# Applying the norms, the residual, eps and b2 on other engines, and moving the Gram rows, in a fused graph-network and mixture-of-experts layer

**Trace summary.** The page is one execution under the profiler, slowest core; times in us unless marked ns, Lnnn a source line. Parts: engine busy times, 40 slices in busy tenths (PEclk is TensorE's granted clock), DMA queues, the critical chain, the costliest instruction groups (busy, mean ns, idle before and its releaser), DMA issues. The chain is left out here.

```text
span 1937.2 us, 33793 instructions
## 1 busy us (share of the span) xinstructions
PE 1690.1 (87%) x11751; PEld 1543.1 (80%) x11751; DVE 1340.6 (69%) x2919; ACT 905.9 (47%) x1519; POOL 756.0 (39%) x689
## 2 busy tenths in 40 slices
PE   6999988789999999999989999989899988588871
PEld 5887877679988998888878888888888887587861
DVE  3777777557777766778777777787777776356563
ACT  1554443335555554554544555444455544344540
POOL 2112211661102571333476122256632237474265
PEclk7999999989999999999999999999999998898996
DMA  6345442434435656534565444456645457698895
GB/s 204 135 159 192 146 136 71 147 104 146 138 110 191 211 168 204 177 129 159 189 239 198 165 158 161 154 180 220 216 162 178 127 180 260 246 306 293 306 374 188
DMA packets 189961, 359.69 MB, mean 186 GB/s; under 512 B 20528, under 2 KB 98272, under 8 KB 189664
## 3 DMA queue, kind: packets, MB, share of 16 engines
q1 hardware_dynamic: 164976, 290.37, 44.5%
q0 software_dynamic: 24576, 67.14, 10.2%
q10 hardware_dynamic: 240, 0.03, 0.0%
HBM read 344.88 MB, written 154.14 MB: 258 GB/s over the span
## 5 line engine op out<-in xcount | busy, mean ns | idle before, releaser
L1253 PE MATMUL O<-W_hi,act_hi 128*128 128x256 f32 x1024 | 303.3, 296 | 25.1 <-DVE act_lo L1081 24.6
L668 POOL DMA_INDIRECT late<-ys,slot x256 | 261.7, 1022 | 161.1 <-issue 86.4
L654 POOL DMA_INDIRECT xs<-late,slot x256 | 262.2, 1024 | 111.5 <-issue 75.7
L1081 DVE TENSOR_TENSOR act_lo<-y,act_hi 128x512 fp32r<-128x512 f32 x256 | 236.0, 922 | 86.7 <-ACT act_hi L764 84.9
L1254 PE MATMUL O<-W_lo,act_hi 128*128 128x256 f32 x1024 | 287.7, 281 | 0.0
L1255 PE MATMUL O<-W_hi,act_lo 128*128 128x256 f32 x1024 | 287.5, 281 | 0.0
L758 ACT ACTIVATE y<-y,cols 128x512 f32<-128x512 f32 x256 | 184.4, 720 | 193.8 <-DVE y L1076 192.7
L827 ACT ACTIVATE gelu<-F,b_of 128x256 f32<-128x256 f32 x340 | 142.8, 471 | 249.7 <-PE F L1255 198.0
L1253 PE MATMUL F<-bT_hi,w_in 128*128 128x256 f32 x680 | 213.9, 315 | 23.4 <-DMA w_in<-w1d 22.7
L1253 PE MATMUL A<-agg_hi,W_hi 128*128 128x512 f32 x512 | 213.9, 418 | 18.7 <-DVE y L1076 17.9
L1253 PEld LDWEIGHTS O<-W_hi,act_hi 128*128 128x128 f32 x1024 | 194.6, 190 | 36.2 <-DVE act_lo L1081 32.8
(11 more groups left out here) (166 smaller groups left out, 3994.4 us busy)
## 6 DMA issues: line engine op xcount, KB each, us to landing
w_in<-w1d SPq DMA_DIRECT2D x170, 512.0 KB
w_in<-w2d SPq DMA_DIRECT2D x170, 512.0 KB
xb<-xs SPq DMA_DIRECT2D x170, 256.0 KB, 3.5
ys<-late SPq DMA_DIRECT2D x170, 256.0 KB, 3.7
b_in<-b2d SPq DMA_DIRECT2D x170, 128.0 KB
x_in<-in_x_dram SPq DMA_DIRECT2D x32, 512.0 KB, 6.2
xn2d<-xn SPq DMA_DIRECT2D x32, 512.0 KB, 3.1
x2d<-x SPq DMA_DIRECT2D x32, 512.0 KB, 3.6
```

The lines of the kernel that those rows point to most:

```text
L654: pool.indirect_dma_start(xs_dram[c % 2], bass.IndirectOffsetOnAxis(ap=slot[:, c % 3, t, k:k + 1], axis=0), xst[:, g % 3, b, :], None).the ...
L668: pool.indirect_dma_start(yg[:, u % 4, k, :], None, ys_dram[c % 2], bass.IndirectOffsetOnAxis(ap=slot[:, c % 3, (g - g0) * GB + b, k:k + 1 ...
L1081: dve.tensor_tensor(act_lo[:, J(g, j) % NA, :], y[:, J(g, j) % NA, :], act_hi[:, J(g, j) % NA, :].bitcast(F32), ALU.subtract).then_inc(S[" ...
L1253: pe.matmul(dst, hi, m_hi, start=start, stop=False, skip_group_check=True)
```

**Timings so far.**

| what | value |
|---|---|
| time, median of 3 | 1950.8 us (1948.22 to 1951.44) |
| the profiled execution's own time | 1939.45 us |
| its span | 1937.2 us |
| PE busy | 1690.1 us, 87% |
| DVE busy | 1340.6 us, 69% |
| ACT busy | 905.9 us, 47% |
| POOL busy | 756.0 us, 39% |
| mean granted clock of PE, share of full speed | 0.958 |

**Reference program.**

```python
x = x + gnn(layernorm(x), adj)      # 128 graphs of 128 nodes, 256 features
x = x + moe(layernorm(x))           # 16384 tokens, 8 experts, top 2
# gnn: agg = eps * x + adj @ x;  h = silu(rmsnorm(agg @ W1 + b1) * rms_w);  out = h @ W2 + b2   (256 -> 1024 -> 256)
# moe: for the 2 chosen experts e: weight_e * (gelu(t @ w1[e] + eb1[e]) @ w2[e] + eb2[e])
```

**Modification.** Four things change.

- The two norms and the residual are applied by ACT, as `scale * x + bias` with the bias `-mean * rstd`, instead of by DVE; DVE makes that small bias (`down1` is new). The order of ACT's list changes with it.
- `eps * I` is added by DVE while it copies the transposed adjacency out of its bank, instead of by POOL on the loaded adjacency followed by a copy by ACT.
- `b2` is written by ACT into the two output banks ahead of the projection, whose products all add to it, instead of being added to `x_in` by POOL. Two products in the setup write these banks once.
- In bursts whose first rows are not turned ahead (18 of the 22), PE runs the hidden layer of the first expert block ahead of the Gram rows, and the sums of squares and what follows move back by one block.

```diff
+        def behind_block(it):
+
+            return burst(it) and not plan.turned_first(it)
...
-            def add_eps(g):
-                if g < 2:
-                    pool.wait_ge(S["epsI"], 1)
-                pool.wait_ge(S[f"adj{g % 2}"], 16 * uses(g, 2))
-                pool.tensor_tensor(adj_in[:, g % 2, :, :], adj_in[:, g % 2, :, :],
-                                   eps_ident[:, :].unsqueeze(1).broadcast_to([P, GB, N]), ALU.add).then_inc(S["eps"], 1)
...
-                if n < NG:
-                    if n + 1 < NG:
-                        add_eps(n + 1)
-                    pool.wait_ge(S["xn"], GB * (n + 1))
-                    if n == 0:
-                        pool.wait_ge(S["b2_row"], 16)
-                    pool.tensor_tensor(x_in[:, n % 3, :, :], x_in[:, n % 3, :, :],
-                                       b2_row[:, :].unsqueeze(1).broadcast_to([P, GB, D]), ALU.add).then_inc(S["xb"], 1)
...
+                def fill_bias():
+
+                    if g >= 1:
+                        act.wait_ge(S["x2"], 2 * g)
+                    else:
+                        act.wait_ge(S["b2_row"], 16)
+                        act.wait_ge(S["setup"], 1)
+                    for h in range(2):
+                        act.activation(O[h][:, :].rearrange("p (t d) -> p t d", t=2), b2_row[:, :].unsqueeze(1).broadcast_to([P, 2, D]),
+                                       ACT.Copy).then_inc(S["b2_fill"], 1)
+
+                def norm_rows():
+                    act.wait_ge(S["down1"], n + 1)
+                    if n >= 1:
+                        act.wait_ge(S["ss"], n)
+                    for t in range(GB):
+                        act.activation(xn[:, t, :], x_in[:, n % 3, t, :], ACT.Identity, scale=rstd[:, 0, t:t + 1],
+                                       bias=down1[:, t:t + 1]).then_inc(S["xn"], 1)
+
+                def norm_sums():
+                    act.wait_ge(S["updown"], 2 * (q + 1))
+                    if q >= 1:
+                        act.wait_ge(S["norm_out"], 16 * q)
+                        act.wait_ge(S["xT"], K(q - 1, KC - 1))
+                    for t in range(GB):
+                        act.activation(xn2[:, t, :], x2[:, t, :], ACT.Identity, scale=rstd[:, 1, t:t + 1],
+                                       bias=down[:, t:t + 1]).then_inc(S["xn2"], 1)
+
+                def residual():
+                    act.wait_ge(S["xn2"], GB * (q + 1))
+                    for t in range(GB):
+                        act.activation(x2[:, t, :], x2[:, t, :], ACT.Identity, scale=up[:, t:t + 1],
+                                       bias=down[:, t:t + 1]).then_inc(S["res"], 1)
...
                 if gnn:
                     silu(0)
                     high(0)
-                if nxt:
-                    act.wait_ge(S["adjT"], n + 1)
-                    if n >= 1:
-                        act.wait_ge(S["agg"], K(n - 1, KC - 1))
-                    act.activation(adjT[:, :, :].rearrange("p b n -> p (b n)"), X[0][:, :], ACT.Copy).then_inc(S["adj_sb"], 1)
-                if gnn:
+                    fill_bias()
                     silu(1)
                     high(1)
                 if prv:
-                    copy_xT(0)
+                    norm_sums()
                 if gnn:
                     silu(2)
                     high(2)
+                if prv:
+                    copy_xT(0)
                 if gnn:
                     silu(3)
                     high(3)
+                if nxt:
+                    norm_rows()
+                if gnn:
+                    silu(4)
+                    high(4)
                 if prv:
                     copy_xT(1)
-                if gnn:
-                    silu(4)
-                    high(4)
+                    residual()
+                if gnn:
                     silu(5)
                     high(5)
...
+            def shift_rows(n):
+
+                dve.wait_ge(S["pow1"], n + 1)
+                dve.scalar_tensor_tensor(out=down1[:, :], in0=mean_var[:, 0, :, 0], scalar=-1.0, in1=rstd[:, 0, :],
+                                         op0=ALU.mult, op1=ALU.mult).then_inc(S["down1"], 1)
+
+            def shift_sums(q):
+
+                dve.wait_ge(S["pow2"], q + 1)
+                dve.tensor_scalar(up[:, :], rstd[:, 1, :], 1.0, None, ALU.add).then_inc(S["updown"], 1)
+                dve.scalar_tensor_tensor(out=down[:, :], in0=mean_var[:, 1, :, 0], scalar=-1.0, in1=rstd[:, 1, :],
+                                         op0=ALU.mult, op1=ALU.mult).then_inc(S["updown"], 1)
...
+                if nxt:
+                    dve.wait_ge(S["adjT"], n + 1)
+                    if n >= 1:
+                        dve.wait_ge(S["agg"], K(n - 1, KC - 1))
+                    dve.tensor_tensor(adjT[:, :, :], X[0][:, :].rearrange("p (b n) -> p b n", b=GB),
+                                      eps_ident[:, :].unsqueeze(1).broadcast_to([P, GB, N]), ALU.add).then_inc(S["adj_sb"], 1)
+                if prv and burst(q):
+                    shift_sums(q)
+                if nxt and burst(q):
+                    shift_rows(n)
...
-                if prv:
-                    dve.wait_ge(S["pow2"], q + 1)
-                    if q >= 1:
-                        dve.wait_ge(S["norm_out"], 16 * q)
-                        dve.wait_ge(S["xT"], K(q - 1, KC - 1))
-                    for t in range(GB):
-                        dve.tensor_scalar(xn2[:, t, :], x2[:, t, :], mean_var[:, 1, t, 0:1], rstd[:, 1, t:t + 1],
-                                          ALU.subtract, ALU.mult).then_inc(S["xn2"], 1)
-
-                    dve.tensor_scalar(up[:, :], rstd[:, 1, :], 1.0, None, ALU.add).then_inc(S["updown"], 1)
-                    dve.scalar_tensor_tensor(out=down[:, :], in0=mean_var[:, 1, :, 0], scalar=-1.0, in1=rstd[:, 1, :],
-                                             op0=ALU.mult, op1=ALU.mult).then_inc(S["updown"], 1)
+                if prv and not burst(q):
+                    shift_sums(q)
+                if nxt and not burst(q):
+                    shift_rows(n)
                 if gnn:
                     scaled(3)
                     low(2)
-                if nxt:
-                    dve.wait_ge(S["pow1"], n + 1)
-                    if n >= 1:
-                        dve.wait_ge(S["ss"], n)
-                    for t in range(GB):
-                        dve.tensor_scalar(xn[:, t, :], x_in[:, n % 3, t, :], mean_var[:, 0, t, 0:1], rstd[:, 0, t:t + 1],
-                                          ALU.subtract, ALU.mult).then_inc(S["xn"], 1)
                 if gnn:
                     scaled(4)
                     low(3)
-                if prv:
-                    dve.wait_ge(S["updown"], 2 * (q + 1))
-                    dve.wait_ge(S["xn2"], GB * (q + 1))
-                    for t in range(GB):
-                        dve.tensor_scalar(x2[:, t, :], x2[:, t, :], up[:, t:t + 1], down[:, t:t + 1], ALU.mult, ALU.add).then_inc(S["res"], 1)
...
-                    if k == 1 and nxt and burst(it):
+                    if k == (2 if behind_block(it) else 1) and nxt and burst(it):
                         mean_squares(n)
...
                 def project(j):
                     pe.wait_ge(S["act_lo"], J(g, j))
                     if j == 0:
-                        if g >= 1:
-                            pe.wait_ge(S["x2"], 2 * g)
-                        else:
+                        pe.wait_ge(S["b2_fill"], 2 * (g + 1))
+                        if g == 0:
...
                             mm = three(O[h][:, t * D:(t + 1) * D], act_hi[:, a, ts], act_lo[:, a, ts], W2_hi[:, j, :], W2_lo[:, j, :],
-                                       j == 0 and t == 0, j == NJ - 1)
+                                       False, j == NJ - 1)
                     mm.then_inc(S["prj"], 1)
 
                 def adjacency():
-                    pe.wait_ge(S["eps"], n + 1)
+                    pe.wait_ge(S[f"adj{n % 2}"], 16 * uses(n, 2))
+                    if n == 0:
+                        pe.wait_ge(S["epsI"], 1)
...
                 if nxt:
-                    if burst(it):
+                    if burst(it) and not behind_block(it):
                         gram_rows(0)
                         gram_rows(1)
-                    else:
+                    elif not burst(it):
                         sum_squares()
                 for m in plan.turned_first(it)[1:]:
                     turn(m)
                 for k, m in enumerate(plan.at(plan.run, it)):
                     block_hidden(m)
+                    if k == 0 and nxt and behind_block(it):
+                        gram_rows(0)
+                        gram_rows(1)
                     for o in plan.outs_after(m):
                         block_out(o, A[out_bank(o)], False)
                     t = plan.turned_after(m)
                     if t is not None:
                         turn(t)
-                    if k == 0 and nxt and burst(it):
```

(23 more changed lines are left out.)

**Predicted.** PE was taken to set the pace, with its idle time in the graph-network part as what could be won. 23 + 8 + 8 - 5 = 34 us took 1950.8 to about 1917 us, range 1885 to 1952.

**Effect.** The kernel now needs 3.4% less time.

The changed kernel takes 1881.36 us (median of 4, 1878.09 to 1887.86) against 1949.51 us (median of 4) before, 68 us less: a ratio of 0.9661, 95% interval 0.9625 to 0.9697. The profiled execution took 1887.86 us, the longest of its four, and its span is 1886.1 us; between the two profiled spans lie 51 us, not 68.

What follows compares the result with a forecast made beforehand.

Steps and rivals of the forecast that it cites:

- The step that failed: PE's waits in the graph-network part: projection's wait 8 us less, hidden layer's wait for DVE perhaps 8 us less.
- the two rows that it had sized: PE's waits: the projection's, 24.6 us, loses about a third, 8 us; the hidden layer's for DVE perhaps 8 more.
- The Gram rows: PE's wait ahead of them, 32.9 us, goes in 18 bursts and shrinks with a less loaded DVE: 23 us.
- The norms and the residual on ACT: 128 operations in each of three groups leave DVE; bundles on ACT make PE wait at times, about 5 us.
- the strongest way to the other side: ACT's 1.8 us bundles between silu and high part cost PE about 2 us an iteration: 1981 us; slower, chance 0.14.
- The last stage: The stretch after the last iteration is untouched by the change.

**Why the prediction was wrong.**

The prediction was faster, 1917 us with a range of 1885 to 1952; measured were 1881.36 us, 68 us less than before where 34 were forecast. The direction was right, the size was half.

**The main cause.** POOL no longer adds `eps * I` to the adjacency and `b2` to the input. With these two moved off POOL, to DVE's copy and ACT's fills, and nothing else changed, the kernel took 1889.75 us against 1944.49, a gain of 55 us. The additions cost in two ways. They held up DVE: single low parts took 2.44 us beside POOL's 2.39 us addition, all 37 that took over 1 us overlapped an addition, and the mean fell from 922 to 686 ns without them, 60 us of DVE's time. And they stood ahead of POOL's gathers: fills of the same length that left the low parts at 690 ns, put into the changed kernel, cost 39 us, no less than an addition at the same place (33 us), and DVE's combines ahead of the last low part waited for gathered rows, 72.0 us in sum instead of 35.8. The wait that stood in front of the addition, put back by itself, cost nothing (1882.73 us). With the gathers moved ahead in the kernel before, 14 us came back and DVE was still held up (859 ns for a low part). Both ways end in part on one wait, PE's for the last low parts, so they need not add up, and how the 55 us divide between them stays open beyond those 14.

**The step that failed** is the term for POOL and DVE: 8 us less of PE's wait for the low parts and 8 us less of the hidden layer's wait for DVE, 16 us for all that leaves DVE and POOL. The prediction had seen that low parts take 922 ns against 685 and had put it down to POOL. It then sized the effect by the wait that PE shows for low parts, 24.6 us, as if no more could come back. With the additions alone taken off POOL, the two rows that it had sized did what it said: the wait for the low parts went from 24.6 to 12.8 us and the hidden layer's from 17.9 to 12.8, 17 us for 16 (4 and 6 us in the changed kernel). What it had no term for made the rest. The gap ahead of the Gram rows, which it had counted with their move, fell from 32.9 to 21.1 us with the Gram rows where they were, and the wait for the diagonal matrix that DVE makes from POOL's power (`diag`) from 19.3 to 12.3 us. In the stage with blocks, which holds 43 of the 50 us between the two profiled executions, PE's idle time fell by 27 us, and its busy time for the same products by 16, at a granted clock of 1.00 instead of 0.98. The prediction had no term for PE's busy time or the clock. Here two rows of waits were no bound on what a faster engine gave.

**The Gram rows, forecast at 23 us, measured 12 to 24.** Moved alone they gave 24 us (1923.86 against 1947.85); put back in the changed kernel they cost 12 (1893.19 against 1881.36). They moved in 17 bursts, not 18. The number was near for an incomplete reason, so its closeness is in part luck. Two gaps close, not one: the one ahead of the Gram rows, and one ahead of a block's second product, 28.9 to 13.0 us when the Gram rows move alone. Together that is 37 us, and PE gave 14 of it back in its wait for the low parts, 24.6 to 38.8 us.

**The norms and the residual on ACT, forecast to relieve DVE at a price of about 5 us, gained nothing and cost 0 to 10 us in net.** With them back on DVE and all else changed, the kernel took 1871.28 us against 1881.36; with the Gram rows in the old place too, 1889.75 against 1893.19. They cost 12 us in the iterations without blocks and gave 5 in the stage with blocks. The relief, 111 us less of DVE busy, bought nothing: PE waited 21.7 us for the low parts with the norms on DVE and 20.9 with them on ACT. One such operation took 589 ns on ACT, where the prediction had about 450 ns from a gelu of the same shape, and a new wait of PE for the norm came, 9.8 us. It is in kind the mechanism that the prediction had named as the strongest way to the other side, bundles on ACT that make PE wait, at no more than a sixth of its 64 us.

**The last stage** was forecast untouched; it took 411 us instead of 406 in the profiled executions, at a granted clock of 0.85 instead of 0.89. Over all eleven profiled kernels it took 400 to 411 us, so no run shows that the change touched it.

In sum: -55 for the additions, -18 for the Gram rows on top, +10 for the norms on top is -63, beside 68 measured on another chip. In the other order it is -55, +3 for the norms and -12 for the Gram rows.

**What to carry to other kernels.**

Before moving work between engines, look for operations of DVE that take far longer than the same shape does elsewhere, and lay POOL's timeline and its queue beside them: 123 us of additions on an engine that was 39% busy cost 55 us, through DVE and through the gathers behind them, while the norms, 111 us taken off DVE, gave nothing. The size of a wait in the list points at a place and did not bound the gain here, either way: 37 us of gaps closed gave 24 us of time, and PE's wait for the low parts fell by 4 us in a change that gave 68.

**What the runs showed of the hardware.**

A DVE operation on 128x4 numbers with one tensor input, mean 177 ns in the changed kernel, took 2.36 us while POOL's addition of 2.67 us ran. Three fills on POOL of 2.4 us together lengthened no low part (690 ns). The Trainium skill (SBUF — State Buffer, "Who interferes with whom") states that a `tensor_scalar` on DVE can contend with GpSimd in a mode that uses both port pairs, and that a GpSimd instruction which only writes SBUF doesn't stop a DVE instruction with two SBUF inputs. The 2.36 us fit the first, though no run shows in which mode the operation ran, and the 690 ns agree with the second.

A short idle time of PE can be followed by a cost larger than itself. In the kernel before, PE sat 2.02 us idle for a low part up to 1227.35 us, and within 1 us the granted clock fell to 0.50 for 6.8 us. Windows of that burst (length, busy us of PE, PEld, DVE, ACT and POOL, granted clock, DMA share, GB/s):

```profile
1225.00:1228.20 3.20, 1.18 (x10) 0.99 (x10) 3.17 (x9) 0.28 (x1) 0.76 (x1) 1.00 0.37 82
1228.20:1235.00 6.80, 5.92 (x19) 4.75 (x19) 3.18 (x12) 2.69 (x4) 0.00 (x0) 0.50 0.01 2
```

Clock 0.50 is 1.2 GHz, the lower of the two levels, against 2.4. PE's timeline at the change:

```profile
1227.81 0.28 PE L1253 MATMUL O<-W_hi,act_hi 128*128 128x256 f32 x1
1227.92 0.28 PE L1254 MATMUL O<-W_lo,act_hi 128*128 128x256 f32 x1
...
1228.53 0.41 PE L1255 MATMUL O<-W_hi,act_lo 128*128 128x256 f32 x1
1228.74 0.41 PE L1253 MATMUL O<-W_hi,act_hi 128*128 128x256 f32 x1
```

The same products start 0.11 us apart ahead of it and 0.21 us apart behind it; as an estimate, the 5.92 us of busy time in that window would have taken 3.0 us at the higher level. The link is seen and not tested: of the four waits of 2 us or more in the stage with blocks, three were followed by such a fall and one (2.08 us, up to 897.6 us) was not, and three falls came without one. With the additions off POOL no wait of 1.5 us was left in that stage, and the clock was 0.50 in 10.2 us of it instead of 27.3. This is one way in which a gain can become larger than the waits that it removes.
